# The expert outputs come back in four loads instead of two, ahead of a weight reload that waits for them, and each group of tiles is normalised before the next one's statistics

### What does this kernel compute?

```python
x = x + _L1_ffn_ref(_layernorm(x, axis=-1)[None], ...)[0]    # attention, then a top-2 mixture of 8 experts
x = x + _L2_gnn_ref(_layernorm(x, axis=-1), adj, L2_gnn_W)   # A @ (input * W), A is 1354 x 1354
x = x + _L2_ffn_ref(_layernorm(x, axis=-1)[None], ...)[0]    # next expert layer
...
def _layernorm(x, axis=-1, eps=1e-05):
    m = jnp.mean(x, axis=axis, keepdims=True)
    v = jnp.var(x, axis=axis, keepdims=True)
    return (x - m) / jnp.sqrt(v + eps)
```

### What does the change do?

The loads of the planes become four, one for each group of `STARTS`, each with its own semaphore. The queue waits until all four have landed before it issues the two remaining loads of `adj_lo` (and the expert weights behind them). On VectorE the generic loop `norm`, which ran "add, statistics of g, normalise g-1, low part of g-2", is written out with the order "add g, normalise g-1, statistics of g, low part of g-1". Two semaphores are merged with others of the same meaning; this alters counts, not what is waited for.

```diff
-            for n, (t0, t1) in enumerate(((0, 2), (2, NT))):
+            for n, (t0, t1) in enumerate((group[0], group[-1] + 1) for group in STARTS):
                 sp.dma_start(PL[:, t0:t1, :], planes[2 * P * t0:2 * P * t1, :].rearrange("(t p k) c -> p t (k c)", p=P, k=TOP_K)).then_inc(s_plane[n], 16)
+            for loaded in s_plane:
+                sp.wait_ge(loaded, 16)
             for part in (slice(0, 4), slice(7, NT)):
                 sp.dma_start(adj_lo[:, part, :].bitcast(F32), adj_lo_dram[:, part, :]).then_inc(s_reload[1], 16)
...
                 def combine(g):
-                    dve.wait_ge(s_plane[min(g, 1)], 16)
+                    dve.wait_ge(s_plane[g], 16)
...
-                norm(R[0], 4, s_feat, combine, low_features(2))
+                low = low_features(2)
+                for g, group in enumerate(STARTS):
+                    link(combine(g))
+                    if g > 0:
+                        normalise_tiles(R[0], 4, s_feat, STARTS[g - 1])
+                    for t in group:
+                        ins = nc.vector.bn_stats(stats[:, t, 0:6], tile(x, t))
+                    link(ins)
+                    for t in group:
+                        ins = nc.vector.bn_aggr(mv[:, t, :], stats[:, t, :])
+                    ins.then_inc(s_var, 1)
+                    if g > 0:
+                        low(g - 1)
+                normalise_tiles(R[0], 4, s_feat, STARTS[-1])
+                low(NS - 1)
```

More of the change, by code:

```diff
@@ L282, in build @@
         s_rope = sem("rope_products_ready")
-        s_sq3 = sem("rms_squares_summed")
-        s_rms = sem("rms_ready")
         s_whi = sem("attention_weights_hi")
@@ L346, in build @@
         s_back = [sem(f"block_rows_sent{i}") for i in range(YRING)]
-        s_plane = [sem(f"planes_loaded{n}") for n in range(2)]
+        s_plane = [sem(f"planes_loaded{n}") for n in range(NS)]
         s_wt = sem("weights_transposed")
@@ L1225, in squares @@
                     ins = nc.scalar.activation(dump(t), tile(xn, t), ACT.Square, accum_out=ssq[:, t:t + 1])
-                ins.then_inc(s_sq3, 1)
+                ins.then_inc(s_ssq, 1)
             def tile_squares(j):
@@ L1280, in second_rows @@
             def second_rows(g):
-                act.wait_ge(s_rms, g + 2)
+                act.wait_ge(s_rnorm, NG + g + 2)
                 for t in GROUPS[g]:
@@ L1537, in rms @@
                     c = slice(GROUPS[g][0], GROUPS[g][-1] + 1)
-                    pool.wait_ge(s_sq3, g + 1)
+                    pool.wait_ge(s_ssq, NG + g + 1)
                     link(nc.gpsimd.tensor_scalar(ssq[:, c], ssq[:, c], 1 / P, EPS_RMS, ALU.mult, ALU.add))
-                    nc.gpsimd.tensor_tensor(rnorm[:, c], ssq[:, c], power[:, c], ALU.pow).then_inc(s_rms, 1)
+                    nc.gpsimd.tensor_tensor(rnorm[:, c], ssq[:, c], power[:, c], ALU.pow).then_inc(s_rnorm, 1)
             def send(g):
@@ L1562, in _ @@
             link(nc.gpsimd.tensor_scalar(rs[:], mv[:, :, 1], EPS_LN, None, ALU.add))
-            nc.gpsimd.tensor_tensor(rss[:], rs[:], power[:], ALU.pow).then_inc(s_rms, 1)
+            nc.gpsimd.tensor_tensor(rss[:], rs[:], power[:], ALU.pow).then_inc(s_rnorm, 1)
             pool.wait_ge(s_tt, NG)
@@ L1715, in times_rms @@
             def times_rms(g, dst):
-                dve.wait_ge(s_rms, g + 2)
+                dve.wait_ge(s_rnorm, NG + g + 2)
                 for t in GROUPS[g]:
@@ L1800, in normed_rows @@
                 def normed_rows(g):
-                    dve.wait_ge(s_rms, 1)
+                    dve.wait_ge(s_rnorm, NG + 1)
                     for t in GROUPS[g]:
```

### What did one profiled run look like?

The page is one execution under the profiler, slowest core; times in us unless marked ns, Lnnn a source line. Parts: engine busy times, 40 slices in busy tenths (PEclk is TensorE's granted clock), DMA queues, the critical chain, the costliest instruction groups (busy, mean ns, idle before and its releaser), DMA issues.

```text
span 757.6 us, 12803 instructions
## 1 busy us (share of the span) xinstructions
PE 629.5 (83%) x3534; PEld 484.8 (64%) x3534; DVE 505.1 (67%) x2017; ACT 376.5 (50%) x834; POOL 333.2 (44%) x391
## 2 busy tenths in 40 slices
PE   8793777777777769899889898899969799898997
PEld 7583655555555558686455356789847577676775
DVE  5926899999999996597488665645362635734454
ACT  4403676777677761454735635544311446203564
POOL 2204999999999981172360522544411000210000
PEclk9997899999999999999999969999989889997999
DMA  8964900000000000000230325222090000000011
GB/s 323 367 263 187 310 0 0 0 0 0 0 0 0 0 1 1 14 1 0 75 113 0 92 64 188 87 76 60 30 389 11 7 11 29 18 0 8 22 31 44
DMA packets 25716, 53.49 MB, mean 71 GB/s; under 512 B 5050, under 2 KB 22028, under 8 KB 25036
## 3 DMA queue, kind: packets, MB, share of 16 engines
q1 hardware_dynamic: 24044, 49.62, 18.7%
q0 software_dynamic: 1632, 3.37, 1.3%
HBM read 40.99 MB, written 19.96 MB: 80 GB/s over the span
## 4 chain that ended last, share of the span: by engine, by line
PE 50%; POOL 17%; DVE 13%; issue 11%; DMA 4%; ACT 3%; POOLq 0%; SPq 0%; DVEq 0%; ACTq 0%
POOL rss L1530 13%; POOL work L1525 4%; PE bank L1123 4%; PE bank L1117 4%; PE bank L834 4%; PE bank L701 4%; PE bank L697 3%; PE bank L1020 3%; PE bank L698 3%; DMA work<-in_adj_t 2%; PE bank L931 2%; PE bank L970 2%; PE bank L759 2%; PE bank L760 2%; PE bank L761 2%
## 5 line engine op out<-in xcount | busy, mean ns | idle before, releaser
L732 PE MATMUL bank<-ident,work 128*128 128x128 f32 x330 | 63.6, 298 | 67.3 <-ACT work L1200 64.7
L1525 POOL TENSOR_TENSOR work<-work 128x384 f32<-128x384 f32 x120 | 111.9, 933 | 5.9 <-ACT work L1196 1.9
L726 PE MATMUL bank<-f_m,work 128*128 128x128 f32 x660 | 103.1, 291 | 0.0
L1530 POOL TENSOR_TENSOR rss<-mv,power 128x3 f32<-128x3 f32 x120 | 98.9, 824 | 1.1 <-DVE mv L2304 1.1
L2292 DVE SCALAR_TENSOR_TENSOR work<-bank,rss,f_b 128x128 f32<-128x128 f32 x330 | 94.5, 340 | 5.4 <-POOL rss L1530 4.5
L732 PEld LDWEIGHTS bank<-ident,work 128*128 128x128 f32 x330 | 34.7, 143 | 90.1 <-ACT work L1200 77.7
L1196 ACT ACTIVATE work<-work 128x384 f32<-128x384 f32 x120 | 59.5, 496 | 64.9 <-DVE work L2292 58.2
L726 PEld LDWEIGHTS bank<-f_m,work 128*128 128x128 f32 x660 | 84.1, 194 | 11.5 <-ACT work L1204 8.3
L1423 ACT ACTIVATE work<-bank,pcol 128x512 f32<-128x512 f32 (+1 forms) x84 | 59.6, 725 | 31.6 <-PE bank L761 24.0
L2299 DVE BATCH_NORM_STATS2 stats<-work 128x6 f32<-128x128 f32 x330 | 74.6, 280 | 0.0
L1773 DVE SCALAR_TENSOR_TENSOR x<-bank,wcol,x 128x128 f32<-128x128 f32 x154 | 43.6, 345 | 34.3 <-PE bank L1123 34.2
(11 more groups left out here) (346 smaller groups left out, 1389.3 us busy)
## 6 DMA issues: line engine op xcount, KB each, us to landing
adj_lo_store<-adj_lo SPq DMA_DIRECT2D x1, 7744.0 KB, 21.8
slots_store<-in_slots SPq DMA_DIRECT2D x1, 7735.0 KB, 28.0
work<-in_adj_t SPq DMA_DIRECT2D x10, 704.0 KB, 9.8
adj_lo<-adj_lo_store SPq DMA_DIRECT2D x2, 2816.0 KB, 15.7
w_both<-in_moe_w SPq DMA_DIRECT2D x16, 171.0 KB, 2.4
work<-in_moe_w SPq DMA_DIRECT2D x16, 171.0 KB, 2.4
adj_lo<-adj_lo_store SPq DMA_DIRECT2D x3, 704.0 KB, 5.7
work<-slots_store SPq DMA_DIRECT2D x29, 65.0 KB, 1.9
```

What stands on the lines that cost most here:

```text
L726: last = mm(tile(PS[NF + g], n), tile(R[2], t), f0_m[:], start=True, stop=True)
L732: last = nc.tensor.transpose(tile(PS[g], n), tile(R[0], t), ident[:])
L1525: nc.gpsimd.tensor_tensor(R[0][:, c], R[0][:, c], R[1][:, c], ALU.add).then_inc(s_h1, 1)
L1530: nc.gpsimd.tensor_tensor(rss[:, c], mv[:, c, 1], power[:, c], ALU.pow).then_inc(s_hr, 1)
```

### What were the times without the change?

| what | value |
|---|---|
| measured time, median of three runs (lowest to highest) | 760.08 us (759.48 to 761.45) |
| time of the profiled execution | 759.58 us |
| its span in the profile | 757.6 us |
| mean granted TensorE clock | 0.952 |
| PE, DVE, ACT, POOL busy over the span | 83%, 67%, 50%, 44% |
| share of DMA time on the chain that ended last | 4% |

### What did the forecast say?

The chain was taken to run from the planes' landing through VectorE into TensorE, busy to 581.75 us. Up to 3.9 us gained, less about 0.9 for reload and clock, left 3.0: 757.1 us, range 755.6 to 759.4.

### Faster or slower?

New time over old: 0.995, so faster.

The changed kernel takes 757.24 us (median of ten runs, 753.26 to 759.14) against 759.75 us for the kernel before on the same occasion: a ratio of 0.995, 95% interval 0.9925 to 0.9974, so 2.0 to 5.7 us less. The ratios in this document are not the quotients of the two medians beside them (here 0.997) and can differ from them by some tenths of a per cent. Single runs of either kernel spread over several microseconds, and in the traces of this study the stage of the change begins anywhere from 548.7 to 552.8 us, behind code that the edits do not touch, but for the merged semaphores. So the stage is read from the traces.

A forecast was written before the change was run, and what follows sets the result against it.

The forecast's parts named there:

- the path: TensorE on group 2's high part: begins near 562.4 instead of 566.36 us, so the stage ends up to 3.9 us earlier.
- Group 1 earlier: VectorE's second add: group 1 there when asked for at about 553.4 us, some 2.3 us earlier, ending 2.35 us idle.
- the sharing: Large second plane load: lands only at 555.67 us because it shares the DMA engines with the reload issued at 549.66.
- The order worth 0.6 us: VectorE: normalising group 2 ahead of group 3's statistics, worth an estimated 0.6 us.
- when group 2's high part is ready: VectorE: the high part of group 2, made at 564.52 us before, would start near 561.7.
- The condition that the earlier groups keep up: TensorE could begin group 2 near 562.4 us only if its work on the earlier groups keeps up.
- The reload, nearly free: Held reload lands near 571.3 to 572 us, TensorE asks near 571.1, so it waits a few tenths of a microsecond.
- The clock: First products at the lower level (0.50, 1.2 GHz) make TensorE reach group 2 late; about 0.9 us together with the reload.
- The way to the slower side: Reload lands at about 575 us, TensorE idles, clock at 0.50 for L641's 6.7 us: kernel about 765 us; slower 0.07.

### Why was the prediction right?

Forecast were 757.1 us and a gain of 3.0 us; measured were 757.24 us, 2.5 us below the kernel before by medians (2.0 to 5.7 by the interval), and a stage shorter by 3.6 us in the traces. The direction, the size and the range held, and so did the path: TensorE begins earlier on the high part of group 2 (tiles 4-7), and the stage ends earlier by nearly as much. But one cause given for it was wrong, one term was mis-sized, and two errors about the reload cancelled. That part was luck.

**The main cause.** The stage from the planes' loads to the end of the adjacency product went from 32.9 to 29.3 us, and neither part does it alone: with four loads and VectorE's old order it took 31.6 us, with the new order and two loads 31.6 to 31.7. Four loads let VectorE start on group 1 (tiles 2-3) while the large groups are still under way (idle before the second add: 2.35 us before, none after). In the new order group 0 (tiles 0-1) is normalised behind the add of group 1, so it too comes sooner: TensorE starts on its high part 6.6 us after the first issue, against 8.7 with two loads and 9.6 before. The new order then hands TensorE the low part of group 0 at 7.1 us from the first issue, just when its high part is being multiplied, so TensorE runs on and is not behind when group 2 arrives: it takes it up at 13.5 us (17.5 before). The granted clock stood at 0.50 for about 3.4 us instead of 6.8.

**Group 1 earlier, right; because of the sharing, wrong.** The forecast had VectorE's 2.35 us idle vanish because the reload (the two remaining loads of `adj_lo`) no longer shares the DMA engines with the planes. It vanished, but by the split. With the reload issued right behind the four loads there was no idle time either, and with two loads and the reload held back the 1152 KB load still took 6.2 us (6.5 beside the reload) and VectorE idled 2.11 us. The Trainium skill, page "DMA: Bandwidth & Descriptors", section "Queues, rings and completion order", says that each DMA engine takes descriptors in the order of its ring. These runs agree: the 512 KB and 384 KB plane loads landed 5.9 and 6.5 us after their issue with the reload queued right behind them, 5.8 and 6.3 with it held back. The Trainium skill, page "DMA: Bandwidth & Descriptors", section "Bandwidth", gives 6.15 us of busy time for 1 MB loaded by a queue of GpSimd; this trace has 6.2 us from issue to landing for 1152 KB on the SyncE queue, a different measure on a different queue, and close to it.

**The order worth 0.6 us, mis-sized.** The forecast counted when group 2's high part is ready, and that was right: 3.0 us earlier in the trace, 2.9 forecast. Of these the order brought 0.8 (0.6 forecast), the split the rest. But the forecast priced the order by that alone. Put back with four loads, the old order cost 2.25 us; moving only the low parts back one group cost 1.8, although group 2's high part was then ready 0.3 us sooner still. The condition that the earlier groups keep up was where the order's worth lay. The forecast also had TensorE take up group 2 some 0.7 us after its high part begins, where it took 1.8 before, a gain of 1.1 us that rests on that condition. With the change it did take 0.7. Without the early low part TensorE idles 1.5 to 2.4 us behind the first high products and begins group 2 late, at 15.7 to 16.1 us.

**The reload, nearly free, by two errors that cancel.** The forecast had the reload land 22.6 to 23.3 us from the first issue and TensorE ask for it 8.7 us behind group 2's start. It landed at 24.3 us, because the planes took longer to land and the reload was issued at 7.8 us and not at 6.3. From its issue on it took 16.5 us, within the 16.3 to 17 that the forecast used, though the 432 GB/s given for its 5.8 MB and the weights work out at some 14 us only. And TensorE asks later: nine of the 33 products with `adj_lo` in this stage (L641) use tiles 4 to 6, which an earlier load had brought, and the wait stands behind these nine, 10.4 us from group 2's start. So L641 as a whole does not wait for the reload. With the wait ahead of all 33, as forecast, TensorE would have idled an estimated 2.0 us (24.3 less 13.5 and 8.8). What was left was a wait of 0.41 us, the "few tenths" forecast. With the reload issued right behind the planes it disappears, and the stage is 29.1 us.

**The clock.** It did fall to 0.50, as forecast, but TensorE had caught up by the time that group 2 came (0.15 us idle before it), so with the early low part the clock cost nothing at the end of the stage. Of the 0.9 us taken off for reload and clock, the traces show 0.4, all of it the reload; with the 4.0 us by which group 2 was taken up sooner that gives the 3.6. In the old order the clock cost 0.9 us: with filling products holding it at 1.00 the stage fell from 31.6 to 30.65 us.

**The way to the slower side** (TensorE idle for the reload, then at the lower clock through L641) did not come about: the idle time was 0.41 us and the clock stayed at 1.00 behind it.

### What carries over to other kernels?

When several engines feed one, follow not only when the largest operand is ready but whether the fed engine gets its small early operands in the order in which it uses them: here a low part handed over 3 us later cost 1.8 us, while a large high part that was ready 0.3 us sooner gained nothing. When a consumer waits for part of a large load, first ask whether the load's own size explains the wait before clearing the queue behind it; here splitting helped, and holding the next transfer back only delayed that transfer. Two changes to one pipeline may be worth 1.2 and 1.3 us alone and 3.6 together, as here by one trace of each, so try them together before either is dropped.

### What did the runs show of the hardware?

- A load of 1152 KB landed in 6.5 us with the reload queued behind it (kernel before), in 6.2 us without it, and in 6.1 us with it again (new order, two loads): a transfer queued behind on the same queue did not slow it measurably.
- With the change the planes moved at 240 to 300 GB/s with the DMA engines 0.7 to 0.9 busy, the reload mostly at 380 to 500 GB/s. The four loads, 1408 KB together, had all landed 7.7 us after the first issue, the two loads of the same bytes after 6.5 to 6.9 us: the split brings the first groups early and the last one about 1 us later.
- With ten filling products in place of two ahead of the first high products the granted clock stayed at 1.00, though TensorE then idled 1.8 us; with two it fell to 0.50 in each of the seven other traces of this stage.
